# Attention scores from fp32 q and k on strips of 32 partitions, two heads per step of 1024 columns, in place of bf16 parts stacked on 96 partitions

## What was changed

q and k stay in fp32. Two more matmuls per batch project q and k with the rows already exchanged for the rotation, into the second half of a pair of banks, so nothing is shifted by transfer. Four transfers per batch lay the heads on strips of 32 partitions (16 rows of a head, one row for the maximum, in `strips`). A step of `score_max` is two bf16 matmuls over 16 rows that read the leading halves of the fp32 words, on two strips, into the two banks of a pair; a step of `scores` is two fp32 matmuls over 17 rows. VectorE takes both maxima in one instruction over 1024 columns, ScalarE both exps in one. The part splitting, its stacking, its shifts and the rows of ones in the stacks are gone. The seven loose banks become three pairs and one single bank, shared by everything; gate, up, tanh and Hadamard steps are 1024 wide too. Rounding of x and y moves to GpSimd (for the last batch ScalarE rounds y out of the bank), half of some gate products to VectorE, and the order of all steps and the order of the loads is written anew.

```diff
+PAIRS = 3
-        stacks = sb("stacks", [128, 2, 2, NH, T], BF16)
...
+        strips = [sb(f"strips{b}", [128, 2, 2, T], F32) for b in range(B)]
...
+        ring = [stack.enter_context(nc.psum_tensor(f"pair{i}", [128, 1024], F32)) for i in range(PAIRS)]
+        ring.append(stack.enter_context(nc.psum_tensor("single", [128, 512], F32)))
...
-            def stack_part(b, part):
-                hold(sp, (part1, part2, part3)[part], b + 1)
-                slot_free(b)
-                for terms, dst, w in ((Q_TERMS, q_stack[b], 0), (K_TERMS, k_stack[b], 1)):
-                    for r in range(1, len(terms)):
-                        if terms[r] == part:
-                            sp.dma_start(dst[DH * r:DH * (r + 1), :, :], parts[:, part, w, :]).then_inc(stacked, 16)
...
+            def to_strips(b):
+
+                hold(sp, turned, half_done(b, 1))
+                sp.wait_ge(k_ones_set, B)
+                sp.nop(nofuse=True)
+                for i in range(4):
+                    sp.dma_start(strips[b][32 * i:32 * i + DH, :, :, :], rope_a[32 * i:32 * (i + 1), :, :]) \
+                      .then_inc(spread_out[b], 16)
...
-                end(name, b, pe.matmul(bank(name, b)[:, :], proj_w[name], src, start=True, stop=True))
+                pe.matmul(bank(name, b)[:, 512:1024], turn_w[name], src, start=True, stop=True, skip_group_check=True)
+                end(name, b, pe.matmul(bank(name, b)[:, 0:512], proj_w[name], src, start=True, stop=True,
+                                       skip_group_check=True))
...
-                pe.matmul(s1[p][:, :], q_stack[b][0:rows, h, 128 * c:128 * (c + 1)],
-                          k_stack[b][0:rows, h, :], start=True, stop=True).then_inc(s1_full[p], 1)
+                g, c, half = n // 8, n // 2 % 4, n % 2
...
+                begin(f"mx{n}", b)
+                for i in range(2):
+                    rows, g = rows_of(4 * g + 2 * half + i)
+                    last = pe.matmul(bank(f"mx{n}", b)[:, 512 * i:512 * (i + 1)],
+                                     leading(strips[b][rows, g, 0, 128 * c:128 * (c + 1)]), leading(strips[b][rows, g, 1, :]),
+                                     start=True, stop=True)
+                end(f"mx{n}", b, last)
...
-                pe.matmul(s2[(32 * b + n) % S2][:, :], k_stack[b][0:STACK + 1, h, 128 * c:128 * (c + 1)],
-                          q_stack[b][0:STACK + 1, h, :], start=True, stop=True).then_inc(s2_full, 1)
+                begin(f"sc{n}", b)
+                for i in range(2):
+                    rows, g = with_max(4 * g + 2 * half + i)
+                    last = pe.matmul(bank(f"sc{n}", b)[:, 512 * i:512 * (i + 1)], strips[b][rows, g, 1, 128 * c:128 * (c + 1)],
+                                     strips[b][rows, g, 0, :], start=True, stop=True)
+                end(f"sc{n}", b, last)
...
-                act.activation(probs[:, n % 8, :], s2[(32 * b + n) % S2][:, :], ACT.Exp, scale=SCALE).then_inc(exp_done, 1)
+                free(f"sc{n}", b, act.activation(probs[:, slot:slot + 2, :].rearrange("p s n -> p (s n)"),
+                                                 bank(f"sc{n}", b)[:, :], ACT.Exp, scale=SCALE))
...
-                dve.reduce_max(maxima[:, c, h:h + 1], s1[p][:, :], AXX).then_inc(s1_max[p], 1)
+                free(f"mx{n}", b, dve.reduce_max(maxima[:, c, h:h + 2],
+                                                 bank(f"mx{n}", b)[:, :].rearrange("p (c n) -> p c n", c=2), AXX))
...
+            def round_x(b):
+
+                pool.wait_ge(x_factor_done, b + 1)
+                pool.tensor_scalar(centred[:, :], centred[:, :], sc2[:, b, 3:4], ROUND, ALU.mult, ALU.add).then_inc(x_rounded, 1)
```

More of the change, by code:

```diff
@@ L216, in layer @@
         diag_done, kappa_done = sem("diag_done"), sem("kappa_done")
-        tanh_done, glu_done = sem("tanh_done"), sem("glu_done")
+        tanh_done = sem("tanh_done")
+        product_done = [sem(f"product_done{b}") for b in range(B)]
         regrouped = [sem(f"regrouped{b}") for b in range(B)]
@@ L236, in hold @@
                 engine.nop(nofuse=True)
[L238 to L250, removed]
@@ L252, in third, with ones_in, rows_of, with_max @@
-        def third(engine, b):
-            engine.wait_ge(part2, b + 1)
-            engine.tensor_tensor(parts[:, 2, :, :], rope_c[:, :, :], parts[:, 1, :, :], ALU.subtract).then_inc(part3, 1)
+        def ones_in(engine, b):
+            engine.memset(strips[b][:, :, 1, :], 1.0).then_inc(k_ones_set, 1)
+        def rows_of(h):
+            return slice(32 * (h % 4), 32 * (h % 4) + DH), h // 4
+        def with_max(h):
+            return slice(32 * (h % 4), 32 * (h % 4) + DH + 1), h // 4
+        def leading(ap):
+            return ap.bitcast(BF16)[:, 1::2]
@@ new lines, in halves, with half_done, turn, product @@
+        def halves(b):
+            return ((1, 2), (0, 1)) if b == 0 else ((0, 2),)
+        def half_done(b, i):
+            return b + 1 + (i if b == 0 else 1)
+        def turn(engine, b, i):
+            lo, hi = halves(b)[i]
+            for w in range(lo, hi):
+                moved(engine, "qk"[w], b)
+            rows = slice(None), slice(lo, hi), slice(None)
+            engine.tensor_tensor(rope_a[rows], rope_a[rows], rope_b[rows], ALU.add).then_inc(turned, 1)
+        def product(engine, b, q):
+            moved(engine, f"up{q // 2}", b)
+            cols = slice(512 * q, 512 * (q + 1))
+            engine.tensor_tensor(z[b % 2][:, cols], z[b % 2][:, cols], glued[b][:, cols], ALU.mult).then_inc(product_done[b], 1)
@@ L340, in store @@
                 sp.dma_start(out[b], x_in[:, b, :]).then_inc(stored, 16)
-            load_consts(1)
-            load_consts(0)
-            for n in range(0, 2):
-                load_x(n)
+            load_proj(1)
+            load_proj(0)
+            load_c(0)
+            load_x(0)
+            load_table()
+            load_x(2)
+            load_x(1)
             load_c(1)
-            load_c(0)
-            load_x(2)
-            load_consts(2)
             load_weight(0, 0)
+            load_late()
@@ L394, in _ @@
-            for n in range(0, 3):
-                stack_part(3, n)
+            max_in(0, 1)
+            for n in range(0, 8):
+                load_weight(2, n)
+            max_in(1, 0)
+            to_strips(3)
+            max_in(1, 1)
+            for n in range(0, 2):
+                max_in(2, n)
             for n in range(0, 2):
-                stack_max(2, n)
-            for n in range(0, 3):
+                max_in(3, n)
+            for n in range(0, 2):
                 regroup(0, n)
-            stack_max(3, 0)
@@ L589, in _ @@
-            project(0, 'k')
             project(1, 'q')
-            project_v(0)
+            bias_product()
+            for n in range(0, 2):
+                project_v(n)
             project(2, 'q')
+            score_max(0, 0)
+            project_v(2)
+            for n in range(1, 9):
+                score_max(0, n)
             project(2, 'k')
-            project_v(1)
-            bias_product()
+            max_transpose(0, 0)
+            for n in range(9, 12):
+                score_max(0, n)
@@ L596, in _ @@
             project(3, 'q')
-            for n in range(0, 17):
+            for n in range(0, 2):
+                scores(0, n)
+            weight_sum(0)
+            for n in range(12, 14):
                 score_max(0, n)
-            weight_sum(0)
-            score_max(0, 17)
-            max_transpose(0, 0)
-            score_max(0, 18)
-            project(3, 'k')
-            score_max(0, 19)
-            project_v(2)
-            for n in range(20, 32):
-                score_max(0, n)
@@ L608, in _ @@
[L608 to L623 removed]
+            weigh(0, 0)
@@ new lines, in _ @@
+            score_max(0, 14)
+            scores(0, 2)
+            score_max(0, 15)
+            score_max(1, 0)
+            scores(0, 3)
+            score_max(1, 1)
+            weigh(0, 1)
+            max_transpose(0, 1)
+            score_max(1, 2)
+            scores(0, 4)
+            score_max(1, 3)
+            scores(0, 5)
+            score_max(1, 4)
+            for n in range(6, 8):
+                scores(0, n)
+            weight_sum(1)
+            weigh(0, 2)
+            score_max(1, 5)
@@ L624, in _ @@
+            scores(0, 8)
+            score_max(1, 6)
+            weigh(0, 3)
             scores(0, 9)
             score_max(1, 7)
-            weigh(0, 1)
-            max_transpose(0, 1)
+            project(3, 'k')
             score_max(1, 8)
-            project_v(3)
-            for n in range(9, 12):
+            scores(0, 10)
+            weigh(0, 4)
+            score_max(1, 9)
+            max_transpose(1, 0)
+            scores(0, 11)
+            for n in range(10, 12):
                 score_max(1, n)
-            weight_sum(1)
@@ L633, in _ @@
-            scores(0, 10)
+            scores(0, 12)
             score_max(1, 12)
-            for n in range(11, 13):
```

(349 more changed lines are left out.)

1193 lines of the change are left out of this document (402 added, 791 removed), and 43 rows, old and new, of the table RING.

## What the kernel has to compute

```python
def xattn(x, c, Wq, bq, Wk, bk, Wv, bv, Wo, bo):      # x, c: (32, 128, 512); 8 heads of 16
    q, k, v = _proj(Wq, bq, x), _proj(Wk, bk, c), _proj(Wv, bv, c)
    ...                                                # split in heads, (b, h, t, 16)
    q, k = _rope(q, 8), _rope(k, 8)                    # x * cos + rotate_half(x) * sin on 8 of the 16
    scores = jnp.einsum('bhqd,bhkd->bhqk', q, k) / jnp.sqrt(jnp.float32(16))
    p_attn = jax.nn.softmax(scores, axis=-1)           # 512 x 512 per head
    out = jnp.einsum('bhqk,bhkd->bhqd', p_attn, v)
    ...
    return _proj(Wo, bo, out)

def ffn(x, w_gate, w_up, w_down):                      # 512 -> 2048 -> 512, ternary weights, 8-bit activations
    intermediate = silu(bitlinear(x, w_gate)) * bitlinear(x, w_up)
    return einsum(act_quant(fwht(intermediate)), weight_quant(w_down))   # fwht: Walsh-Hadamard over 2048

x = x + xattn(_layernorm(x), ctx, ...)
x = x + ffn(_layernorm(x), ...)
```

## Where the time went without the edit

| what | value |
|---|---|
| median time | 301.84 us (301.11 to 302.58, 2 runs) |
| the profiled execution | 301.11 us; its slowest core's span 299.6 us |
| spans of the 8 cores | 291.1 to 299.6 us |
| TensorE (PE) busy | 234.0 us, 78% |
| VectorE (DVE) busy | 185.8 us, 62% |
| ScalarE (ACT) busy | 177.2 us, 59% |
| GpSimd (POOL) busy | 83.2 us, 28% |

### One profiled run, no edit

The page is one execution under the profiler, slowest core; times in us unless marked ns, Lnnn a source line. Parts: engine busy times, 40 slices in busy tenths (PEclk is TensorE's granted clock), DMA queues, the critical chain, the costliest instruction groups (busy, mean ns, idle before and its releaser), DMA issues.

```text
span 299.6 us, 5483 instructions; the slowest of 8 cores (291.1 to 299.6 us)
## 1 busy us (share of the span) xinstructions
PE 234.0 (78%) x1428; PEld 106.5 (36%) x1432; DVE 185.8 (62%) x341; ACT 177.2 (59%) x285; POOL 83.2 (28%) x69
## 2 busy tenths in 40 slices
PE   0561866878875769879999999999999888831975
PEld 0230301411321101234434344345658574521832
DVE  0559188577888602797888897885537993140351
ACT  0064205596889798777767774678882565450370
POOL 8300014763577405660001310011500345100000
PEclk9976555555999755599999999999999999985798
DMA  5989998999267096790000261200251033674001
GB/s 131 270 262 229 161 166 217 191 147 360 78 200 249 28 123 69 97 115 2 2 2 3 36 63 10 37 3 2 46 77 21 21 53 52 61 79 56 37 22 48
DMA packets 22732, 28.69 MB, mean 96 GB/s; under 512 B 2064, under 2 KB 16560, under 8 KB 22704
## 3 DMA queue, kind: packets, MB, share of 16 engines
q1 hardware_dynamic: 22704, 28.35, 50.2%
HBM read 15.73 MB, written 1.05 MB: 56 GB/s over the span
## 4 chain that ended last, share of the span: by engine, by line
PE 48%; DVE 15%; issue 10%; DMA 10%; SPq 9%; ACT 5%; POOL 2%; DVEq 1%; ACTq 0%; POOLq 0%
PE pv L507 10%; PE s L493 8%; PE s L469 8%; SPq L335 5%; DVE maxima L1392 5%; PE ring L543 5%; DMA stacks<-parts 4%; DMA stacks<-stacks 3%; PE ring L445 3%; DMA c_in<-in_ctx 3%; SPq L320 2%; PE ring L583 2%; PE s L543 2%; PE ring L453 2%; PE ring L561 2%
## 5 line engine op out<-in xcount | busy, mean ns | idle before, releaser
L1392 DVE TENSOR_REDUCE maxima<-s 128x1 bf16<-128x512 f32 x128 | 84.7, 685 | 22.6 <-PE s L469 22.2
L1018 ACT ACTIVATE probs<-s 128x512 f32<-128x512 f32 x128 | 73.3, 594 | 26.1 <-PE s L493 24.4
L469 PE MATMUL s<-stacks 96*128 96x512 bf16 (+1 forms) x96 | 43.5, 464 | 12.1 <-DVE maxima L1392 11.5
L493 PE MATMUL s<-stacks 97*128 97x512 bf16 x96 | 40.6, 433 | 3.8 <-ACT probs L1018 3.7
L507 PE MATMUL pv<-probs,v_ext 128*17 128x512 f32 x256 | 39.0, 682 | 1.1 <-ACT probs L1018 0.9
L469 PEld LDWEIGHTS s<-stacks 96*128 96x128 bf16 (+1 forms) x96 | 9.2, 98 | 44.3 <-issue 42.5
L1769 POOL TENSOR_TENSOR stage_a<-stage_a 128x512 f32<-128x512 f32 x8 | 10.6, 1327 | 51.0 <-DVE stage_a L1489 50.9
L1763 POOL TENSOR_SCALAR stage_a<-stage_a,w_inv 128x1024 f32<-128x1024 f32 x16 | 18.3, 1162 | 15.5 <-DVE w_inv L1329 15.5
L445 PE MATMUL ring<-c_in,proj_const 128*128 128x512 f32 x8 | 7.3, 1007 | 17.5 <-DMA c_in<-in_ctx 10.8
L493 PEld LDWEIGHTS s<-stacks 97*128 97x128 bf16 x96 | 9.5, 102 | 30.9 <-issue 28.6
L1493 DVE TENSOR_REDUCE ymax<-stage_a 128x1 f32<-128x512 f32 x16 | 10.6, 682 | 15.2 <-ACT stage_a L1051 15.1
(11 more groups left out here) (161 smaller groups left out, 424.6 us busy)
## 6 DMA issues: line engine op xcount, KB each, us to landing
stacks<-parts SPq DMA_DIRECT2D x36, 128.0 KB, 5.6
stage_a<-in_wg_t SPq DMA_DIRECT2D x8, 512.0 KB, 9.1
stage_b<-in_wu_t SPq DMA_DIRECT2D x8, 512.0 KB, 11.3
stage_a<-in_wd_t SPq DMA_DIRECT2D x8, 512.0 KB, 6.7
stage_a<-stage_a SPq DMA_DIRECT2D x32, 64.0 KB
stacks<-stacks SPq DMA_DIRECT2D x32, 64.0 KB
stage_b<-parts SPq DMA_DIRECT2D x12, 128.0 KB, 5.0
x_in<-in_x SPq DMA_DIRECT2D x4, 256.0 KB, 8.1
```

Of the source, the lines that this page charges most:

```text
L469: pe.matmul(s1[p][:, :], q_stack[b][0:rows, h, 128 * c:128 * (c + 1)], k_stack[b][0:rows, h, :], start=True, stop=True).then_inc(s1_full[p ...
L493: pe.matmul(s2[(32 * b + n) % S2][:, :], k_stack[b][0:STACK + 1, h, 128 * c:128 * (c + 1)], q_stack[b][0:STACK + 1, h, :], start=True, sto ...
L1018: act.activation(probs[:, n % 8, :], s2[(32 * b + n) % S2][:, :], ACT.Exp, scale=SCALE).then_inc(exp_done, 1)
L1392: dve.reduce_max(maxima[:, c, h:h + 1], s1[p][:, :], AXX).then_inc(s1_max[p], 1)
```

## A guess before measuring

The prediction took waiting for data until about 70 us and TensorE from 140 to 230 us as the bounds. Its terms summed as 302 - 15 + 3 + 3 - 8 = 285 us, range 268 to 303 us.

## Measured

New time over old: 1.128, so slower.

The changed kernel takes 344.0 us (median of 14 executions, 337.1 to 347.6) against 301.2 us for the kernel before (12 executions): a ratio of 1.128, with a 95% interval of 1.117 to 1.139. It is 12.8% slower. The profiled execution took 339.9 us; its cores' spans are 316.2 to 338.4 us, against 291.1 to 299.6 us before.

What follows compares the result with a forecast made beforehand.

Steps and rivals of the forecast that it cites:

- The matmuls for the maxima start about 10 us earlier: Start of the kernel, until about 70 us: four remaining transfers let maxima and first exps start earlier, gaining 15 us.
- Matmuls on two row strips overlap: Score steps: two row strips overlap as column strips do, where four fp32 matmuls of 512 columns take 1.05 us together.
- In the TensorE-bound stretch the sum is even: From 140 to 230 us: scores plus maxima against 24.4 us a batch before, no change to 1 us more, 3 us in all.
- The strongest way to the other side: Score steps: without overlap 2.1 us each, 64 us more in all, partly hidden; about 335 us; slower by over 2%: 0.11.
- Eight more projections: Projections of q and k: some 9 us more TensorE, while it has idle time, so about 3 us on the path.
- Wider steps of VectorE and ScalarE: Maxima and exp: 64 fixed costs of 0.1 to 0.15 us saved per engine; 8 us on the chain up to 140 us.
- The sum of gains, 17 us: Whole kernel: 15 us from the earlier start and 8 us from wider steps, less 3 and 3 us of added TensorE work.

## Looking back

### Why the prediction was wrong

The main cause of the outcome is the TensorE clock. Score matmuls that contract 16 or 17 partitions on two strips keep TensorE busy 95.6 of 100 us between 100 and 200 us, and the granted clock there is 0.50, 1.2 GHz, where the kernel before had 0.88 on average and 1.0 from 140 us on. With the same matmuls contracting 64 partitions on each strip the clock was 1.00 in that stretch and the kernel took 291.1 in place of 344.0 us (0.963 and 1.128 of the kernel before), though its scores were then sums over two heads. With the kernel before contracting 16 partitions in place of 96 and 97, the clock was 0.50 from 60 to 200 us, and it took 375.4 us.

The low clock costs this much because the second kind of scores is in fp32: with one bf16 pass in its place, on the same 17 rows, the clock stayed at 0.50 to 0.67 up to 160 us and the kernel took 289.2 us, as TensorE was busy 229.4 us in place of 291.6.

The Trainium skill, on the page "TensorE: Matmul & The Clock Gate", section "What's actually happening", says that the gate sets the clock by how busy the PE has been recently. Taken as the busy time of the profile, this does not hold here: TensorE was 95.6% busy with the clock at its low level. The measurement decides.

Point by point:

- *The matmuls for the maxima start about 10 us earlier, and the first exp near 54 us, some 15 us sooner.* Right. The first matmul for the maxima came at 27.1 us in place of 37.2, and the first score that feeds exp at 51.9 us in place of 68.9; four transfers to the strips replace the parts and their stacking.
- *Matmuls on two row strips overlap, so a step of two heads takes as long as one fp32 matmul.* Right: 2.08 us for the step and 2.08 us for a lone fp32 matmul beside it; at the full level, with rows filled, 1.02 to 1.13 us. The same page of the Trainium skill, in "Part 3: Packing small matmuls — row/col tiling", says that small matmuls at different tile positions run concurrently in the same array, and the trace agrees.
- *In the TensorE-bound stretch the sum is even, 17 to 18 us of fp32 scores and 6 to 7 us of maxima a batch.* This step failed. Its durations, 1.05 to 1.1 us for fp32, were read where the clock was 1.0 and the score matmuls had 96 and 97 rows, and were carried over to matmuls of 17 rows as if the clock were a property of the stretch and not of what runs in it. Between 100 and 200 us the clock was 0.50 and a step of fp32 scores took 2.08 us. Over the whole span, low and full clock together, the fp32 scores were busy 95.4 us, or 23.9 us a batch, where 17 to 18 was forecast; the scores for the maxima 8.6 us a batch, where 6 to 7 was; and the product with v went from 39.0 to 52.3 us, which the sum did not hold at all. A hint stood in the trace before: the scores for the maxima of the first batch, which contracted 16 rows, ran at 0.50 to 0.59 of the clock between 20 and 60 us. TensorE had idle time there too, so it proved nothing, but it was there.
- *The strongest way to the other side: the strips do not overlap, and the kernel takes about 335 us.* The time is close to the 344.0 us by luck, the mechanism was not this one. Without overlap a step would have taken twice the 2.08 us of a lone fp32 matmul at the low level; it took 2.08.
- *Eight more projections add some 9 us of TensorE.* The projections of q and k were busy 25.5 us in place of 14.0, so 11.5 us more, part of it at the low clock. What that cost on the path no run separates.
- *Wider steps of VectorE and ScalarE save 6 to 9 us of busy time each.* Right in busy time, 7.3 us for the maxima and 8.5 us for exp. From 100 to 200 us TensorE was busy 95.6 us and these two engines 47.5 and 49.4, so the saving bought nothing there.
- *The sum of gains, 17 us.* With 64 partitions a strip, and the full clock from 100 us on, nearly the same program took 291.1 us in place of 302.2 beside it, 11 us less. So the forecast gain had the right sign for a TensorE at full clock, and was too large by 6 us.

What stays open is which property of a matmul counts besides its rows. The columns of the product with v, 17 of 32 on each strip, were not varied. With 64 partitions a strip the strips themselves are wider too, and the added rows carry another head's values beside zeros in q. Only the kernel that contracts all 32 partitions of the same strips keeps these apart: its added rows hold zeros in q and ones in k, its executions took 305.4 to 319.0 us in place of 344.0, and its clock changed between the levels up to 160 us. Whether 64 partitions a strip with zeros alone in the added rows would have the full clock was not run.

### What to carry to other kernels

A matmul duration read from a trace holds at the clock of that stretch, and here the clock depended on what TensorE ran after the change: where a change makes matmuls contract fewer rows, price them at both levels, and look at the granted clock of both kernels before any wait. TensorE that is busy 95% of the time at 0.50 is the sign. Filling rows that add nothing to the result is worth a trial, as it adds no column to stream: padding to 32 partitions a strip brought the 344.0 us down to 315.3 us, where the kernel before takes 301.2. Taking passes away helps as much where the clock stays low: 289.2 us with one bf16 pass, whose scores are less accurate.

### What the runs showed of the hardware

- The time of a list of TensorE instructions with the same columns and passes depended on the number of contracted partitions: 344.0 us with 32 or 34 rows a step, 315.3 us (305.4 to 319.0) with 64, 291.1 us with 128.
- Matmuls of other kinds pay for neighbours that contract few rows. With 16 rows in the scores of the kernel before, the untouched fp32 product with v went from 39.0 to 55.3 us busy.
- A share of dense matmuls did not bring the full clock back: in that kernel the FFN gate and up matmuls of 128 rows filled 14.5 of the 60 us from 140 to 200 us, and the clock was 0.50 on the slowest core.
- Two fp32 matmuls of 17x128x512 on two row strips, into two banks, took as long as one of 128x128x512: 2.08 us at the low level.
- Cores of one execution part ways by when their clock rises: spans of 316.2 to 338.4 us in the changed kernel, where the fastest core had its clock at 1.00 from 180 us and the slowest only after 200 us; 283.6 to 290.0 us with 128 rows filled.
